# Recurrent attention stage: wider small products, two state products moved, other unread products on TensorE

**Profiler page.** How to read it: one execution, slowest core, us unless ns; L and a number is a source line. 1 busy time by engine, 2 the same in 40 slices (tenths; PEclk the granted TensorE clock), 3 DMA queues, 4 the chain that set the end, 5 groups by cost and what they waited for, 6 DMA issues and landing times. The chain is left out here.

```text
span 5491.2 us, 114204 instructions
## 1 busy us (share of the span) xinstructions
PE 4614.2 (84%) x46091; PEld 3085.0 (56%) x46383; DVE 2886.2 (53%) x9510; ACT 2083.8 (38%) x4120; POOL 574.6 (10%) x1302
## 2 busy tenths in 40 slices
PE   4488999999999974888889899888878988788784
PEld 2356776767767753555555555555444665465563
DVE  6634554545545543776777766667546223433333
ACT  2223332323323321666666666666433332222221
POOL 3301110111101112111111111111000000000000
PEclk6689999999999986999999999999889998788785
DMA  0010000000000012000000000000010010000000
GB/s 25 2 32 9 2 2 2 2 2 2 2 2 2 2 44 63 9 4 9 4 4 9 4 9 4 6 1 1 1 39 1 1 43 1 1 1 1 1 1 9
DMA packets 32295, 49.53 MB, mean 9 GB/s; under 512 B 8244, under 2 KB 23638, under 8 KB 31136
## 3 DMA queue, kind: packets, MB, share of 16 engines
q1 hardware_dynamic: 28448, 38.27, 2.2%
q10 hardware_dynamic: 2304, 2.11, 0.1%
q0 software_dynamic: 1024, 1.78, 0.1%
HBM read 37.72 MB, written 4.19 MB: 8 GB/s over the span
## 5 line engine op out<-in xcount | busy, mean ns | idle before, releaser
L1160 PE MATMUL psum<-g_still,ident_bf 128*128 128x512 bf16 (+5 forms) x2616 | 732.0, 318 | 60.2 <-issue 58.1
L2288 DVE TENSOR_REDUCE l_m<-psum 128x2 bf16<-128x512 f32 x768 | 503.9, 692 | 153.2 <-PE psum L1893 151.2
L2164 ACT ACTIVATE l_probs<-psum,l_mcol 128x1024 f32<-128x1024 f32 x384 | 406.3, 1109 | 161.5 <-PE psum L1931 161.5
L1160 PEld LDWEIGHTS psum<-g_still,ident_bf 128*128 128x128 bf16 x2876 | 331.2, 130 | 91.9 <-issue 29.0
L1893 PE MATMUL psum<-l_kb,l_qmb 32*128 32x256 bf16 x1536 | 296.6, 274 | 55.7 <-DVE l_m L2288 51.8
L1241 ACT ACTIVATE g_th<-g_pre 128x256 f32<-128x256 f32 x512 | 191.6, 417 | 370.0 <-DVE g_pre L1274 370.0
L1171 PE MATMUL psum<-g_gx,ident 128*128 x1536 | 298.5, 300 | 0.0
L1274 DVE TENSOR_TENSOR g_pre<-g_encp,psum 128x256 f32<-128x256 f32 x512 | 192.7, 418 | 186.9 <-PE psum L1191 140.1
L1931 PE MATMUL psum<-l_qm,l_keys 32*128 32x256 f32 x3072 | 267.3, 421 | 13.3 <-issue 13.3
L2175 ACT COPY l_heads_out<-psum 128x256 f32<-128x256 f32 (+1 forms) x292 | 130.0, 445 | 372.4 <-PE psum L1957 190.1
L1957 PE MATMUL psum<-l_probs,l_v 128*32 128x256 f32 x3072 | 223.3, 411 | 46.6 <-DVE l_o L2328 29.1
(11 more groups left out here) (564 smaller groups left out, 9703.4 us busy)
## 6 DMA issues: line engine op xcount, KB each, us to landing
s_w<-in_S_w SPq DMA_DIRECT2D x16, 256.0 KB, 4.5
f_w<-in_F_w SPq DMA_DIRECT2D x2, 2048.0 KB, 10.5
l_wf<-in_L_W SPq DMA_DIRECT2D x6, 576.0 KB, 3.9
l_w<-in_L_W SPq DMA_DIRECT2D x1, 3072.0 KB, 10.4
l_nw<-in_L_nw SPq DMA_DIRECT2D x1, 2304.0 KB, 8.0
l_wc<-in_L_W SPq DMA_DIRECT2D x6, 384.0 KB, 3.0
h_w<-in_H_W ACTq DMA_DIRECT2D x16, 129.0 KB, 3.1
h_w<-in_H_W SPq DMA_DIRECT2D x16, 129.0 KB, 3.0
```

Of the source, the lines that this page charges most:

```text
L1160: pe.matmul(psum[:, bank, 0:cols], cst["ident_bf"][:], still[:, 0:cols], start=True, stop=True)
L2164: act.activation(probs[:, u % 2, chunk, :].rearrange("p (g n) -> p g n", g=GROUP), psum[:, 0:GROUP, S * chunk:S * chunk + S], ACT.Exp, bia ...
L2288: dve.tensor_reduce(place, psum[:, c.bank(("max", u, g)), 0:x.tiles * x.width] .rearrange("p (t k) -> p t k", t=x.tiles), AX.X, ALU.min)\
```

**Starting point.**

| what | value |
|---|---|
| time, median of 3 runs (5464.09 to 6521.89) | 5481.63 us |
| time of the profiled execution, its span | 5493.0 us, 5491.2 us |
| PE, PEld busy over the span | 4614.2 us (84%), 3085.0 us (56%) |
| DVE, ACT, POOL busy over the span | 2886.2 us, 2083.8 us, 574.6 us |
| tanh of the recurrent stage, first and last start | 448.8 us, 2005.0 us |
| one step: two exponentials in succession start at | 1499.92 us, 1505.88 us |
| 1430 to 1630 us: PE busy, granted clock | 186.93 us of 200, 0.98 |

**Reference program.**

```python
def step(h, x_t):                       # h: 8 x 128, enc_hiddens: 8 x 64 x 128
    hid = jnp.broadcast_to(h[:, None, :], (Bn, Sn, Hn))
    combined = jnp.concatenate([hid, enc_hiddens], axis=2)
    score = jnp.tanh(jnp.einsum('bsk,kh->bsh', combined, W_att))
    score = jnp.einsum('bsh,h->bs', score, V_att[:, 0])
    attn = jax.nn.softmax(score, axis=-1)
    context = jnp.einsum('bs,bsh->bh', attn, enc_hiddens)
    inp = jnp.concatenate([x_t, context], axis=1)
    gz, gr, gh = jnp.split(inp @ Wi + b, 3, axis=1)
    rz, rr, rh = jnp.split(h @ Uh, 3, axis=1)
    z = jax.nn.sigmoid(gz + rz)
    r = jax.nn.sigmoid(gr + rr)
    hh = jnp.tanh(gh + r * rh)
    h_new = z * h + (1.0 - z) * hh
    return (h_new, h_new)
_, outs = jax.lax.scan(step, last_hidden, jnp.swapaxes(dec_seq, 0, 1))
```

**Change tried.** The products with repeated columns go from 64 to 128 columns (the kept part of the query, three input parts, three state parts). The state products of gates r and z move from ahead of the scores to behind them, under the exponential. The z input of the next step moves from the end of a step to behind the h state product of its own. Of the unread products, two go (256 columns behind the kept part, 320 ahead of the scores), three of 512 columns under the exponential become one of 256, two of 384 become 320, and one of 128 becomes 256.

```diff
--- before.py
+++ after.py
@@ -1149,8 +1149,8 @@
                 def gx(gate, s):
                     return GX[:, gate, :, ds(group * STEPS_A_PASS + s, 1)].rearrange("p b a -> p (b a)")
 
-                def eight_times(cols):
-                    return cols.unsqueeze(1).to_broadcast([P, B, B])
+                def repeated(cols):
+                    return cols.unsqueeze(1).to_broadcast([P, P // B, B])
 
                 @block.tensor
                 def _(pe):
@@ -1168,7 +1168,7 @@
                         last.then_inc(sig[ready], 1)
 
                     def input_part(gate, bank, s):
-                        pe.matmul(psum[:, bank, 0:B * B], cst["ident"][:], eight_times(gx(gate, s)), start=True, stop=False)
+                        pe.matmul(psum[:, bank, 0:P], cst["ident"][:], repeated(gx(gate, s)), start=True, stop=False)
 
                     def turn_part(i, bank, ready):
                         pe.matmul(psum[:, bank, 0:B], crows[:, i, :], shares[:], start=False, stop=True)\
@@ -1176,7 +1176,6 @@
 
                     keep_busy(3, 512, 18)
                     input_part(1, 5, 0)
-                    input_part(0, 4, 0)
                     for s in range(STEPS_A_PASS):
                         hs = h[:, s % 2, :]
 
@@ -1185,34 +1184,35 @@
                                 .then_inc(sig["query_ready"], 1)
                         else:
                             pe.wait_ge(sig["kept_part_ready"], s)
-                            pe.matmul(psum[:, 0, 0:B * B], wa_half[:], eight_times(zh[:]), start=True, stop=False)
-                            keep_busy(3, 256)
+                            pe.matmul(psum[:, 0, 0:P], wa_half[:], repeated(zh[:]), start=True, stop=False)
                             pe.wait_ge(sig["new_part_ready"], s)
                             pe.matmul(psum[:, 0, 0:B], wa[:, 0, :], part[:], start=False, stop=True)\
                                 .then_inc(sig["query_ready"], 1)
                             keep_busy(3, 256)
                             pe.wait_ge(sig["state_ready"], s)
-                        pe.matmul(psum[:, 7, 0:B * B], uh[:, 2, :], eight_times(hs), start=True, stop=True)\
+                        pe.matmul(psum[:, 7, 0:P], uh[:, 2, :], repeated(hs), start=True, stop=True)\
                           .then_inc(sig["state_products_ready"], 1)
-                        pe.matmul(psum[:, 5, 0:B * B], uh[:, 1, :], eight_times(hs), start=False, stop=False)
-                        pe.matmul(psum[:, 4, 0:B * B], uh[:, 0, :], eight_times(hs), start=False, stop=False)
+                        if s >= 1:
+                            pe.wait_ge(sig["tanh_z_ready"], s)
+                        input_part(0, 4, s)
                         if s >= 1:
                             pe.wait_ge(sig["candidate_input_ready"], s)
                         input_part(2, 6, s)
-                        keep_busy(3, 320)
                         for i in range(2):
                             pe.wait_ge(sig["tanh_ready"], 2 * s + i + 1)
                             for p in range(PAIRS):
                                 last = pe.matmul(psum[32 * p:32 * p + 32, 1, 0:C], vneg[:, i, :], th[:, i, p, :],
                                                  start=i == 0, stop=i == 1)
                         last.then_inc(sig["scores_ready"], 1)
-                        keep_busy(3, 512, 3)
+                        pe.matmul(psum[:, 5, 0:P], uh[:, 1, :], repeated(hs), start=False, stop=False)
+                        pe.matmul(psum[:, 4, 0:P], uh[:, 0, :], repeated(hs), start=False, stop=False)
+                        keep_busy(3, 256)
 
                         pe.wait_ge(sig["exp_ready"], s + 1)
                         for i in range(2):
                             last = pe.matmul(psum[C * i:C * i + C, 2, 0:B], attn[:], pick[:, i, :], start=True, stop=True)
                         last.then_inc(sig["attn_turned"], 1)
-                        keep_busy(3, 384, 2)
+                        keep_busy(3, 320, 2)
                         pe.wait_ge(sig["attnT_ready"], s + 1)
                         context_part(1, 3, "context_r_ready")
                         context_part(2, 1, "context_h_ready")
@@ -1229,9 +1229,7 @@
                         if s + 1 < STEPS_A_PASS:
                             pe.wait_ge(sig["tanh_r_ready"], s + 1)
                             input_part(1, 5, s + 1)
-                            keep_busy(3, 128)
-                            pe.wait_ge(sig["tanh_z_ready"], s + 1)
-                            input_part(0, 4, s + 1)
+                            keep_busy(3, 256)
 
                 @block.scalar
                 def _(act):
```

**Forecast.** The prediction took a step to be bound by a closed chain across the engines, with moved work mostly in slack. About 0.05 us at the query over 256 steps, 13 us, from 5481.6 and 5464.1 us gave 5465 us, range 5405 to 5550.

**Effect.** Change in run time: -0.26%.

The kernel after the change takes 5460.88 us (median, 5449.04 to 5472.39) beside 5472.9 us of the kernel before in the same comparison: a ratio of 0.9974, 95% interval 0.9963 to 0.9984. The ratio leaves out one slow run of the kernel before, of 6521.89 us; the two medians alone give 0.9978. The profiled execution took 5456.14 us with a span of 5454.3 us.

A forecast was written before the change was run, and what follows sets the result against it.

The forecast's parts named there:

- two starting times: Times of 5481.6 us and its lower neighbour 5464.1 us, from which the prediction took its gain to reach 5465 us.
- The query: Query product on PE: without the unread 256-column product ahead, it can start some 0.03 to 0.08 us earlier each step.
- The prediction's doubt: At the query: the widened kept part might take back the earlier start of 0.03 to 0.08 us.
- the term that was left out: Ahead of the contexts: the prediction gave no gain or loss for cutting two unread products from 384 to 320 columns.
- the step that failed: Ahead of the scores: the 0.22 us wait ends on ACT's tanh, so taking two state products away gains nothing by itself.
- A wide product: Under the exponential: about 0.25 us each in a row; two and the short filler need 0.6 us, so no delay.
- the feared way to the other side: Some 0.4 us gap ahead of the scores lowers the clock; half the steps lose about 1 us: 5,610 us; slower overall 0.11.

**Why the prediction was right in the time and partly wrong in its terms.**

The prediction gave 5465 us, a gain of about 13 us through the query alone; 5460.88 us were measured, beside 5472.9 us before. The sign and the size came out right, but they are a sum of three effects, of which the prediction had one; that the two others, which it put at nothing, nearly cancel is luck. Its sum is loose too: 13 us off its two starting times, 5481.6 and 5464.1 us, give 5468.6 and 5451.1 us, and it took 5465 us between them without a stated weight.

**The main cause.** The step fell from 5.96 to 5.89 us because two wanted products no longer stand behind so many unread columns in PE's order: the query starts 0.08 us earlier and the contexts about 0.06 us earlier, while the scores end 0.06 us later (from the start of tanh to the minimum of the scores), held back by the two widened input products ahead of them. Shown apart: with the unread product between the query's parts alone left out, the kernel took 0.9966 (0.995 to 0.9982) of the time before, and the recurrent stage was 10.8 us shorter; with the two unread products ahead of the contexts alone cut from 384 to 320 columns, 0.9978 (0.9964 to 0.9992), the stage 13.8 us shorter. With the z and h input products of the kernel after, and with them the z state product, put back to 64 columns the loss at the scores was gone, 0.9953 (0.9938 to 0.9968). In the traces the stage was 17.4 us shorter after the change and 33.1 us shorter with this loss removed. The granted clock was 1.00 from 1630 to 1830 us in all these kernels, so it is not the cause.

**The query: right, with the cause a little off.** The prediction said that the unread product (the filler) of 256 columns behind the kept part held the product back, and gave 0.03 to 0.08 us a step. It was the upper end. The delay lay in the weights more than in the product: before, they began at 1503.55, when the filler's own product began at 1503.54, and 0.13 us after the part had ended; after, they begin 0.05 us after its end (1502.71 against 1502.49 + 0.17). Leaving the filler out alone gave 0.23 us from the part's start to the weights, moving the z input away with the filler kept gave 0.22, both together 0.22, where it had been 0.30. The two gains do not add: either one brings the weights to 0.05 or 0.06 us after the part's end, about what the handshake from DVE takes. The prediction's doubt that the widened kept product could take the gain back did not come true.

**The contexts: the term that was left out.** The prediction's sum had no entry for the two products cut from 384 to 320 columns. The trace of the kernel before names DVE's copy of the turned shares as the end of this wait:

```profile
1506.47 0.50 PE L1160 MATMUL psum<-g_still,ident_bf 128*128 128x384 bf16 x2
1506.58 0.17 DVE L1282 COPY g_attnT<-psum 128x8 f32<-128x8 f32 x1
...
1506.90 0.59 PEld L1166 LDWEIGHTS psum<-g_encw,g_attnT 128*32 128x32 f32 x24 [0.32 <-DVE g_attnT L1282]
```

The same place in the kernel after:

```profile
1499.81 0.45 PE L1160 MATMUL psum<-g_still,ident_bf 128*128 128x320 bf16 x2
1499.92 0.17 DVE L1280 COPY g_attnT<-psum 128x8 f32<-128x8 f32 x1
...
1500.18 0.59 PEld L1166 LDWEIGHTS psum<-g_encw,g_attnT 128*32 128x32 f32 x24 [0.27 <-DVE g_attnT L1280]
```

Before, the copy ended at 1506.75 and the weights began 0.15 us later, yet a handshake from DVE to PE needs no more than 0.05 us at the query after the change. What fits is the unread record, which ends at 1506.97, 0.07 us behind the weights' start. In the kernel after (1499.81 + 0.45 against 1500.18) and in the run with only these products shortened (1503.07 + 0.45 against 1503.44) the weights start 0.08 us ahead of that record's end, and both times they moved when the record did. The Trainium skill, in TensorEngine Tiling (Array Packing), section Key Properties, says that changing the tiling mode drains TensorE. The rows agree as far as they go: the contexts have weights of 128x32 behind unread products with weights of 128x128 and start near the end of the record in front, while the query's weights, of 128x128 like those in front, began with it before the change (1503.55 against 1503.54). No run here changed the tile shape alone.

**The scores: the step that failed.** The prediction read the 0.22 us ahead of the scores as a wait that ends on ACT, so that the work ahead of them lay in slack and changing it neither gained nor lost. In truth PE's own row of work set the first scores before as well as after. Rows of the kernel before, then of the kernel after:

```profile
1504.43 0.75 ACT L1241 ACTIVATE g_th<-g_pre 128x256 f32<-128x256 f32 x2 [1.28 <-DVE g_pre L1274]
...
1504.78 0.32 PE L1160 MATMUL psum<-g_still,ident_bf 128*128 128x320 bf16 x1
1505.03 0.36 PEld L1206 LDWEIGHTS psum<-g_th,g_vneg 128*32 128x32 f32 x16 [0.22 <-ACT g_th L1241]
...
1505.62 0.23 DVE L1278 TENSOR_REDUCE g_smin<-psum 128x1 f32<-128x64 f32 x1 [0.89 <-PE psum L1206]
```

```profile
1503.39 1.03 PE L1171 MATMUL psum<-g_gx,ident 128*128 x4
1503.60 0.75 ACT L1239 ACTIVATE g_th<-g_pre 128x256 f32<-128x256 f32 x2 [1.21 <-DVE g_pre L1272]
1504.35 0.27 PEld L1204 LDWEIGHTS psum<-g_th,g_vneg 128*32 128x32 f32 x16 [0.33 <-ACT g_th L1239]
1504.35 0.43 PE L1204 MATMUL psum<-g_th,g_vneg 128*32 128x64 f32 x16
...
1504.85 0.23 DVE L1276 TENSOR_REDUCE g_smin<-psum 128x1 f32<-128x64 f32 x1 [0.96 <-PE psum L1204]
...
1505.04 0.39 PE L1208 MATMUL psum<-g_h,g_uh 128*128 128x128 f32 x2
...
1505.27 0.27 PE L1160 MATMUL psum<-g_still,ident_bf 128*128 128x256 bf16 x1
```

A first tanh of 0.42 us had ended at 1504.85 before, and the scores' weights began 0.18 us later, at 1505.03, 0.07 us ahead of the end of the record in front (1504.78 + 0.32). After, it had ended at 1504.02 and they waited until 1504.35, again 0.07 us ahead of the end of the input products (1503.39 + 1.03). Before, this cost nothing, because the second half still had to wait for the second tanh, which ended at 1504.43 + 0.75 = 1505.18. After, the first half was so late that all 16 weight loads ran in one row, and the minimum came 1.25 us after the start of tanh instead of 1.19: the first half, counted from the start of tanh, began 0.15 us later (0.75 instead of 0.60), and 0.06 us of that reached the end. Moving the two state products away had freed room, but two widened input products took more: a product shows as two passes, each with its own weight load, and those of the input products follow each other about 0.21 us apart (four in a record of 1.03 us), while the widened state products at L1208 (two passes, 1505.04 to the next product at 1505.27) take about 0.11 us a pass. Where the same products had 64 columns again, four of them took a record of 0.60 us, and the scores started 0.05 us after their tanh.

**A wide product: the size held for state, not for input.** The prediction put one at about 0.25 us from the weight loads of 0.30 us for two. Under the exponential that held: from the first weights of the two state products to the next unread product it took 0.56 us (1504.71 to 1505.27), and the turned shares' weights began 0.06 us after the exponential's end, as before. Their idle time of 0.22 us is no measure of the room left there: the record of that unread product ends at 1505.27 + 0.27, 0.06 us behind their start at 1505.48. For the input products it was off by a factor of 1.7: two passes of 0.21 us each are 0.42 us.

**The clock: the feared way to the other side did not come.** The prediction gave 5,610 us if the gap of some 0.4 us ahead of the scores lowered the clock. The weight loads stood idle there for 0.33 us in each step, but the product stream had no such gap: the record of the input products ran to 0.07 us behind the start of the scores, and PE's busy time from 1630 to 1830 us rose from 192.33 to 197.53 us. The granted clock there stayed at 1.00, the level of 2.4 GHz, as before. What a gap of 0.4 us would do is not shown.

**What to carry to other kernels.**

Where an engine runs in order, look at what stands in the instruction directly ahead of the wanted one, also when the trace names another engine as what ended the wait: if that releaser ended 0.13 to 0.18 us earlier and handshakes elsewhere in the same trace take 0.05 to 0.06, the engine's own queue is the cause. Work moved out of one place of a closed chain comes back at another; measure each piece against the chain's slack there, and look for gains that cancel when the sum is small. Price a widened product by one that reads its operand with the same layout.

**What the runs showed of the hardware.**

- A product whose 128 streamed columns repeat 8 elements that lie 256 elements apart (`GX`, one token of 8 rows) takes about 0.21 us a pass, one that repeats 8 adjacent elements (`h`) about 0.11 us. At 64 columns both take about 0.11 us: four passes of the input products had a record of 0.60 us in place of 1.03, and two passes of a state product took 0.23 us before (1504.09 to 1504.32). The Trainium skill, in Advanced Engine Details and Errata, section SBUF Cachelines, says that accesses which land on a different 16-byte line each pay a penalty. The rows agree in direction; the layout alone was not changed in any run.
- The first weights of a product with another tile shape began 0.07 to 0.08 us ahead of the modelled end of the record in front, at the scores and the contexts of the kernel before and after and at the contexts of the run with shorter unread products there.
